# A decoder layer on eight cores: the steps around the second half's first norm in a new order, and that norm's Newton steps on GpSimd

## The chip, the cores and the metric

One Trainium2 chip, 8 cores. Each core computes one of the 8 batch elements; no data passes between cores. The metric is the device time of the slowest core, in microseconds.

## The reference

Per batch element, x and ctx are 512 tokens by 256 channels. Three residual parts, each followed by a layer norm without scale or offset:

```python
# 1: causal linear attention, 16 heads of 64, with a gate
q = elu(x @ w_q) + 1;  k = elu(x @ w_k) + 1;  gate = sigmoid(x @ w_gate)
out = (q . cumsum(k v)) / (q . cumsum(k) + 1e-6) * gate
x = layernorm(x + out @ w_out)
# 2: softmax attention onto ctx, 16 heads of 16
x = layernorm(x + softmax(qh kh^T / 4) vh @ W_o + b_o)
# 3: a product in the frequency domain of the channels
x = layernorm(x + real(ifft(fft(x) @ w_freq)) + bias)
```

## The kernel before

The kernel is written by hand, engine by engine: `@block.tensor`, `@block.scalar`, `@block.vector`, `@block.gpsimd` and `@block.sync` each hold one list of instructions, run in order, with semaphores between them. No scheduler moves anything. An engine whose next instruction waits does nothing else.

The 512 tokens are two halves of 256. Part 1 goes through 8 units (half, quad of heads), `for i in range(1, UNITS)`. Unit 7 is `LAST`. Its gated output leaves in three pieces of work: `turn_gated` (TensorE transposes it, L518, ScalarE's `whole_pair` copies it from PSUM as `gated_whole`), `out_project(LAST)` (L536) and the norm.

Part 2 goes through 32 steps, `STEPS`, group of four heads by tile of 128 keys, (grp, kt); four steps make a group, eight groups the two halves. For step n TensorE runs:

- `scores_by_key(n)` (L732): scores into two of the three banks PJ0, PJ1, T0, which ScalarE reads through an exponential (L1037), written to `probs`;
- `scores_by_query(k)` (L603), a "row unit": scores of another layout, only for the maxima. VectorE reduces each of its two banks (`row_maxima`, L1250). There are 32 row units, four for a group. Units 0 to 15 use the banks S0 and S1 alone, so each must wait until VectorE has reduced the one ahead of it; from unit 16 the banks are S0, S1 and T1, and the queries are those of the second half;
- `weigh(n - 1)` (L746): the values weighed by `probs`, summed in bank OA over a group;
- and, at the steps that a few tables name, something extra.

The extras, all in the loop `for n, (grp, kt) in enumerate(STEPS)` (TensorE, ScalarE and VectorE each have such a loop):

- `max_rows(g)` (L611, ScalarE L951, VectorE L1256): the maxima of group g, transposed and split into two parts. SP and GpSimd then send them by DMA into `qs` (`stack_maxima`, L293). Step 4g, the first of group g, waits until they have landed;
- the second half's first norm: `norm_statistics` on VectorE (L1192, L1178, L1183), then `scales`, a reciprocal square root by a seed and three Newton steps (L1204 to L1210, 11 instructions on 128x2 elements, each waiting for the one ahead of it), then `norm_first` on ScalarE (L936);
- `turn_x1` (L552, copied by ScalarE as `x1_whole`) and `project_queries` (L575) make the second half's queries. `high_queries` (ScalarE L923) and `low_queries` (VectorE L1239) split them in two parts, and `stack_queries` (L285) sends them by 3 DMAs on SP's and 3 on GpSimd's queue. Row unit 16, the first of the second half, waits for all six;
- `spectrum` (L706) and `mix_matrix` (L716): the matrix of part 3, in bank OB, ready early and needed late;
- `turn_back(g)` (L756): a finished group's sums, transposed into OB, which VectorE divides (`normalise`);
- `turn_tile` (L779) from step 24 on, for the output projection of the first half.

Where each stands is in tables of numbers (`ROWS_AT`, `MAXIMA_AT`, `TURN_X1` and so on). A bank is written again only when its readers have freed it (`claim`). Ahead of `turn_tile` at steps 24, 29 and at the end stands a wait of another kind:

```python
            def evacuated_last(*banks):
                for bank in banks:
                    pe.wait_ge(evacuated[bank], uses[bank])
```

It waits until the latest use of OB has been read. At step 24 that is `max_rows(7)`, issued just ahead, while what `turn_tile` reads is what `normalise` wrote from the last `turn_back`.

The queues of DMAs, in order: SP and GpSimd both send the maxima of groups 0, 1, 2, then the second half's queries, then the maxima of group 3 and on. So the queries' DMAs stand behind the maxima of group 2 on both.

Of the kernel before, what the change touches and what calls it, by code (L numbers as in the profile page):

```python
# [19 lines left out]
def decoder_kernel(nc, x, x_turned, ctx_turned, w_kv, w_vg, w_qk, w_out, w_qo, qk_bias, b_v, b_o, w_fold, f_bias,  # L20
# [16 lines left out]
    with ExitStack() as stack:  # L37
# [323 lines left out]
        def _(pool):  # L361
# [15 lines left out]

            stack_queries(pool, 0, 1)
# [15 lines left out]
        def _(pe):  # L394
# [262 lines left out]
            for i in range(1, UNITS):  # L657
# [151 lines left out]
            pe.wait_ge(filled, 8)  # L809
            for n, (grp, kt) in enumerate(STEPS):  # L810
# [16 lines left out]
                if n == TURN_GATED:
                    turn_gated(LAST, OB)
                if n == PROJECT_GATED:
                    out_project(LAST)  # L830
# [4 lines left out]
                if n == TURN_ATT:  # L835
                    evacuated_last(OB)
# [619 lines left out]
```

## Time and profile before

| what | us |
|---|---|
| median of 3 runs | 217.32 |
| lowest, highest | 215.93, 221.24 |
| the profiled execution | 216.65 |
| its span, slowest core (core 6) | 214.9 |
| spans of the eight cores | 211.2 to 214.9 |

The page and the trace are of core 6. The profiled execution's own time is 1.75 us above the span of its slowest core. PE is TensorE, PEld its weight loads, DVE VectorE, ACT ScalarE, POOL GpSimd, SP SyncE; a q behind a name is the engine's sequencer or queue. A timeline row gives start, duration, engine, line, operation, tiles out and in, the number of instructions, and in brackets how long the engine had been idle before it and what ended that. Rows of like instructions are merged, and matmuls in full fp32 count twice in the trace. A bracket names a line: L603 is `scores_by_query`. The time axis starts with the first instruction.

### The profile page before, as it was taken

To read this page: it belongs to the slowest core of one execution; us is meant where nothing else is said; L and a number is where in the kernel's file an instruction comes from. 1 tells how busy PE (TensorE), PEld (TensorE's weight loads), DVE (VectorE), ACT (ScalarE), POOL (GpSimd) and SP (SyncE) were. 2 spreads that over 40 slices of the span, in tenths; PEclk is the share of its full clock that TensorE was granted. 3 is DMA by queue.
4 is the path that set the end of the run, shared out by engine and by line. 5 is a ranking of instruction groups with operands and counts; after the bars stand their busy time and mean duration, and the time that the engine had idled before them with its cause. 6 is when DMAs were issued, how large, how long until landed. Compare 5 with 4: busy or idle time off the path is not lost.

```text
span 214.9 us, 3909 instructions; the slowest of 8 cores (211.2 to 214.9 us)
## 1 busy us (share of the span) xinstructions
PE 189.4 (88%) x1488; PEld 141.3 (66%) x1488; DVE 141.9 (66%) x340; ACT 104.4 (49%) x211; POOL 22.0 (10%) x40
## 2 busy tenths in 40 slices
PE   0499999999999999999998988698898997989960
PEld 0497998998878989888767945355453443556750
DVE  1258698968398588644956888657377996263383
ACT  3287556636345432542322063535647876568132
POOL 8400000000000000050000101015104111000000
PEclk9999999999999999999999999669999999699999
DMA  5999976369600000072000000006300000000002
GB/s 80 305 174 207 296 232 127 90 84 267 236 0 3 0 0 3 0 119 32 0 0 3 2 0 5 0 2 106 45 0 2 6 2 1 6 0 3 0 0 98
DMA packets 7102, 13.63 MB, mean 63 GB/s; under 512 B 1644, under 2 KB 2732, under 8 KB 7084
## 3 DMA queue, kind: packets, MB, share of 16 engines
q1 hardware_dynamic: 6012, 12.29, 22.2%
q0 software_dynamic: 928, 1.08, 4.4%
q8 instruction: 12, 0.20, 0.5%
q14 instruction: 6, 0.05, 0.1%
q10 hardware_dynamic: 144, 0.00, 0.0%
HBM read 9.57 MB, written 0.52 MB: 47 GB/s over the span
## 4 chain that ended last, share of the span: by engine, by line
PE 69%; DVE 12%; ACT 7%; DMA 6%; issue 3%; SPq 1%; ACTq 0%; DVEq 0%
PE ps_PJ L408 18%; PE ps_T L408 8%; PE ps_OA L746 6%; PE ps_S L603 4%; PE ps_OA L508 3%; DMA wqk_lo<-raw 3%; PE ps_S L461 3%; PE ps_PJ L732 3%; PE ps_OB L508 3%; DMA raw<-in_w_qk 3%; DVE rowmax L1250 3%; PE ps_OB L505 2%; ACT arena L1037 2%; PE ps_T L732 1%; PE ps_OB L756 1%
## 5 line engine op out<-in xcount | busy, mean ns | idle before, releaser
L1250 DVE TENSOR_REDUCE rowmax<-ps_S 128x1 f32<-128x512 f32 x53 | 34.5, 685 | 6.1 <-PE ps_S L603 5.3
L1037 ACT ACTIVATE arena<-ps_PJ 128x512 f32<-128x512 f32 x43 | 24.4, 593 | 17.2 <-PE ps_PJ L732 16.9
L408 PE MATMUL ps_PJ<-ta_hi,wqk_hi 128*128 128x256 f32 x64 | 20.4, 319 | 8.9 <-DVE wqk_lo L1102 8.5
L746 PE MATMUL ps_OA<-arena,v 128*32 128x256 f32 x256 | 21.8, 414 | 0.3 <-ACT arena L1016 0.3
L408 PEld LDWEIGHTS ps_PJ<-ta_hi,wqk_hi 128*128 128x128 f32 x64 | 13.1, 205 | 9.9 <-DVE wqk_lo L1102 8.7
L408 PE MATMUL ps_PJ<-ta_lo,wqk_hi 128*128 128x256 f32 x64 | 18.8, 294 | 0.0
L408 PE MATMUL ps_PJ<-ta_hi,wqk_lo 128*128 128x256 f32 x64 | 18.8, 294 | 0.0
L896 ACT ACTIVATE arena<-ps_PJ 128x512 f32<-128x512 f32 x16 | 9.6, 597 | 15.1 <-PE ps_PJ L408 15.0
L901 ACT ACTIVATE v<-ps_PJ 128x256 f32<-128x256 f32 x14 | 5.4, 385 | 20.7 <-PE ps_PJ L408 20.7
L1108 DVE SCALAR_TENSOR_TENSOR arena<-arena 128x512 f32<-128x512 f32 x16 | 11.1, 691 | 6.2 <-ACT arena L897 6.1
L1037 ACT ACTIVATE arena<-ps_T 128x512 f32<-128x512 f32 x21 | 12.5, 594 | 2.9 <-PE ps_T L732 2.8
L408 PEld LDWEIGHTS ps_PJ<-ta_lo,wqk_hi 128*128 128x128 f32 x64 | 13.2, 206 | 0.0
L408 PEld LDWEIGHTS ps_PJ<-ta_hi,wqk_lo 128*128 128x128 f32 x64 | 13.1, 204 | 0.0
L908 ACT ACTIVATE arena<-ps_T 128x512 f32<-128x512 f32 (+1 forms) x8 | 3.9, 492 | 16.6 <-PE ps_T L473 16.6
L408 PE MATMUL ps_PJ<-wvg_hi,ta_hi 128*128 128x512 f32 x28 | 11.7, 418 | 0.0
L408 PE MATMUL ps_PJ<-wvg_lo,ta_hi 128*128 128x512 f32 x28 | 11.1, 396 | 0.0
L408 PE MATMUL ps_PJ<-wvg_hi,ta_lo 128*128 128x512 f32 x28 | 11.0, 394 | 0.0
L1136 DVE TENSOR_TENSOR arena<-ps_S,ident_mask 128x512 f32<-128x512 f32 x16 | 10.3, 683 | 0.0
L285 POOL DMA_DIRECT2D wqk_hi<-raw x3 | 1.6, 545 | 84.4 <-ACT raw L923 84.4
L746 PEld LDWEIGHTS ps_OA<-arena,v 128*32 128x32 f32 x256 | 5.2, 110 | 7.6 <-issue 5.8
L897 ACT ACTIVATE arena<-ps_PJ 128x512 f32<-128x512 f32 x16 | 9.5, 593 | 0.0
L461 PE MATMUL ps_S<-arena 64*128 64x128 f32 x128 | 9.3, 285 | 0.0
(266 smaller groups left out, 479.8 us busy)
## 6 DMA issues: line engine op xcount, KB each, us to landing
raw<-in_w_vg SPq DMA_DIRECT2D x4, 512.0 KB, 14.4
raw<-in_w_qk SPq DMA_DIRECT2D x3, 512.0 KB, 15.9
raw<-in_w_out SPq DMA_DIRECT2D x4, 256.0 KB, 12.0
raw<-in_w_fold SPq DMA_DIRECT2D x2, 512.0 KB, 10.1
raw<-in_x_turned SPq DMA_DIRECT2D x2, 256.0 KB, 4.8
raw<-in_w_qk SPq DMA_DIRECT2D x2, 256.0 KB, 6.0
raw<-in_ctx_turned SPq DMA_DIRECT2D x1, 512.0 KB, 9.6
raw<-in_w_kv SPq DMA_DIRECT2D x2, 256.0 KB, 12.9
```

Of the source, the lines that this page charges most:

```text
L408: last = pe.matmul(out, lhs[i], rhs[j], start=start and n == 0, stop=stop and n == 2, skip_group_check=True)
L461: last = pe.matmul(ps[SB[h]][:, ch], k1[hd, i % 2, ch], q1[hd, i % 2, ch], start=True, stop=True)
L508: last = pe.matmul(o[:, h * V1:(h + 1) * V1], sT[:, h, ch], v1[:, i % 2, e, 2 * j + h, :], start=False, stop=True, skip_group_check=True)
L603: pe.matmul(ps[bank][:], qs[u][r, j, (t % 2) * P:(t % 2 + 1) * P], ks_of(j, r, slice(0, T)), start=True, stop=True).then_inc(full_dve[bank ...
L732: last = pe.matmul(ps[bank][:, jj * HALF:(jj + 1) * HALF], ks_of(2 * g + jj, r, slice(kt * P, (kt + 1) * P)), qs[u][r, 2 * g + jj, :], sta ...
L746: last = pe.matmul(ps[OA][32 * j:32 * j + 32, 0:HALF], v2[:, kt, 4 * (grp % 4) + j, :], probs[:, n % 2, 2 * m + jj, :], start=(kt == 0), s ...
L896: act.activation(e_part[:, side, :], ps[PJ[side]][:], ACT.Exp)
L897: act.activation(r_part[:, side, :], ps[PJ[side]][:], ACT.Relu).then_inc(elu_halves, 1)
L1037: act.activation(probs[:, n % 2, 2 * m:2 * m + 2, :], ps[bank][:].rearrange("p (h t) -> p h t", h=2), ACT.Exp, scale=QUERY_SCALE).then_inc ...
L1108: dve.scalar_tensor_tensor((q1, k1)[side][:, i % 2, :], e_part[:, side, :], 1.0, r_part[:, side, :], ALU.min, ALU.add).then_inc(evacuated[ ...
L1136: dve.tensor_tensor(sT[:, h, :].rearrange("p (c t) -> p c t", c=4), ps[SB[h]][:].rearrange("p (c t) -> p c t", c=4), causal.unsqueeze(1).t ...
L1250: dve.tensor_reduce(rowmax[:, 4 * u + j // 2, t % 2, at_col:at_col + 1], ps[bank][:], X, ALU.max).then_inc(evacuated[bank], 1)
```

## The change

The tables get a new order for steps 0 to 11, and some work moves out of its place:

- unit 7 (`LAST`) attends both its tiles one after the other, and `gated(7, 1)` on VectorE moves ahead of row unit 5;
- `turn_gated(LAST)` goes ahead of the loop, `out_project(LAST)` from step 2 to 0, the norm's statistics with it, `norm_first` from the end of step 3 to the end of step 2, `turn_x1` from 4 to 3, `project_queries` from 5 to 4;
- `max_rows(1)` from step 2 to 0; `spectrum` from step 7 to 0 and from bank OB to OA; `mix_matrix` from step 11 to 7; row units 7 to 19 move with the tables, unit 16 from step 9 to the end of step 8;
- the Newton steps leave VectorE. GpSimd has 15 instructions in the place of VectorE's 11, each but the last followed by a wait for itself, ahead of the maxima of group 2 in its queue;
- `evacuated_last(OB)` becomes `attention_turned(g)`, which waits for the reading of group g's own `turn_back`.

```diff
-        ROWS_AT = {0: 6, 1: 7, 2: 8, 3: 10, 4: 11, 5: 12, 6: 14, 7: 15, 9: 16, 10: 17, 11: 18,
-                   **{n: n + 8 for n in range(12, 24)}}
-        ROW_BESIDE_GATED, ROW_BESIDE_QUERIES, ROW_BESIDE_MIX = 9, 13, 19
-        MAXIMA_AT = {2: 1, 5: 2, 8: 3, 12: 4, 16: 5, 20: 6, 24: 7}
+        ROWS_AT = {0: 6, 1: 8, 2: 9, 3: 10, 4: 11, 5: 13, 6: 14, 7: 15, **{n: n + 8 for n in range(9, 24)}}
+        ROW_BESIDE_GATED, ROW_BESIDE_QUERIES, ROW_BEHIND = 7, 12, {8: 16}
+        MAXIMA_AT = {0: 1, 5: 2, 8: 3, 12: 4, 16: 5, 20: 6, 24: 7}
-        TURN_GATED, PROJECT_GATED, TURN_X1, PROJECT_QUERIES = 0, 2, 4, 5
-        SPECTRUM_AT, MIX_AT = 7, 11
+        PROJECT_GATED, TURN_X1, PROJECT_QUERIES = 0, 3, 4
+        SPECTRUM_AT, MIX_AT = 0, 7
...
+            def after(ins):
+                own[0] += 1
+                ins.then_inc(pool_done, 1)
+                pool.wait_ge(pool_done, own[0])
+            def scales(ts):
+                v, t, y = rs_v[:, ts], rs_t[:, ts], rs_y[:, ts]
+                pool.wait_ge(variance_summed, 1)
+                after(pool.tensor_scalar(y.bitcast(I32), v.bitcast(I32), -0.5, float(RSQRT_SEED), ALU.mult, ALU.add))
+                for _n in range(3):
+                    after(pool.tensor_tensor(t, y, y, ALU.mult))
+                    after(pool.tensor_tensor(t, t, v, ALU.mult))
+                    after(pool.tensor_scalar(t, t, -0.5, 1.5, ALU.mult, ALU.add))
+                    after(pool.tensor_tensor(y, t, y, ALU.mult))
+                after(pool.tensor_tensor(t, mv[:, ts, 0], y, ALU.mult))
+                pool.tensor_scalar(rs_m[:, ts], t, -1.0, None, ALU.mult).then_inc(scale_ready, 1)
...
-            for grp in range(3):
+            for grp in range(2):
                 stack_maxima(pool, grp, 1)
+            scales(slice(2, 4))
+            stack_maxima(pool, 2, 1)
...
+            def attention_turned(grp):
+                pe.wait_ge(evacuated[OB], turned_back[grp])
...
                 if n == TURN_ATT:
-                    evacuated_last(OB)
+                    attention_turned(3)
...
                 if n == PROJECT_GATED:
-                    row_maxima(ROW_BESIDE_GATED)
                     norm_statistics((1,), [(), [(T1, 0), (T1, C)]], False)
-                    scales((1,), False, True)
+                    dve.sem_inc(variance_summed, 1)
```

In the rows below, ps_PJ, ps_T, ps_S, ps_OA and ps_OB are PSUM banks; a name is without its number. First TensorE between the last projection of unit 6 and the norm's turning. Before, from step 1 on:

```order
L603 MATMUL ps_S<-ks_rest,wqk_hi 128x512 x2
L746 MATMUL ps_OA<-arena,v 32x256 x4
L611 MATMUL ps_OB<-ident_mask,rowmax 4x128 x2
L536 MATMUL ps_T<-raw,arena 128x256 x2
L603 MATMUL ps_S<-ks_rest,wqk_hi 128x512 x2
L536 MATMUL ps_T<-raw,arena 128x256 x2
L732 MATMUL ps_PJ<-wqk_hi,wx_hi 128x256 x4
L603 MATMUL ps_S<-ks_rest,wqk_hi 128x512 x2
L746 MATMUL ps_OA<-arena,v 32x256 x4
```

And now, from the last row unit of unit 7 on (every line number is higher by 19 to 25: L622 is `scores_by_query`, L751 `scores_by_key`, L555 the projection, L727 the spectrum):

```order
L622 MATMUL ps_S<-wx_lo,wqk_hi 128x512 x2
L537 MATMUL ps_OB<-ident_mask,arena 128x128 x4
L751 MATMUL ps_PJ<-wqk_hi,wx_hi 128x256 x4
L622 MATMUL ps_S<-wx_lo,wqk_hi 128x512 x2
L555 MATMUL ps_T<-raw,arena 128x256 x2
L622 MATMUL ps_S<-wx_lo,wqk_hi 128x512 x2
L555 MATMUL ps_T<-raw,arena 128x256 x2
L630 MATMUL ps_OB<-ident_mask,rowmax 4x128 x2
L727 MATMUL ps_OA<-raw 128x256 x4
```

The projection stands ahead of step 1, and the spectrum right behind it, between the projection and the turned norm (L571), which is three steps further on.

GpSimd from its first bias addition on, before and then now:

```order
L375 TENSOR_TENSOR acc<-acc,bo_rows 128x512
L293 DMA wqk_hi<-raw 1x2x256 x6
L285 DMA wqk_lo<-raw 16x8x256 x3
L375 TENSOR_TENSOR acc<-acc,bo_rows 128x512
```

```order
L376 TENSOR_TENSOR acc<-acc,bo_rows 128x512
L294 DMA wqk_hi<-raw 1x2x256 x4
L390 TENSOR_SCALAR rs_y<-rs_v 128x2
L392 TENSOR_TENSOR rs_t<-rs_y 128x2
L393 TENSOR_TENSOR rs_t<-rs_t,rs_v 128x2
L394 TENSOR_SCALAR rs_t<-rs_t 128x2
L395 TENSOR_TENSOR rs_y<-rs_t,rs_y 128x2
...
L396 TENSOR_TENSOR rs_t<-mv,rs_y 128x2
L397 TENSOR_SCALAR rs_m<-rs_t 128x2
L294 DMA wqk_hi<-raw 1x2x256 x2
L286 DMA wqk_lo<-raw 16x8x256 x3
```

The fifteen small instructions stand between the maxima of group 1 and those of group 2; the queries' three DMAs are behind both, as before.

TensorE from `mix_matrix` to row unit 16, now:

```order
L735 MATMUL ps_OB<-raw 128x256 x4
L751 MATMUL ps_PJ<-wqk_hi,ks_rest 128x256
L751 MATMUL ps_T<-wqk_hi,ks_rest 128x256
L751 MATMUL ps_PJ<-wqk_hi,ks_rest 128x256
L751 MATMUL ps_T<-wqk_hi,ks_rest 128x256
L765 MATMUL ps_OA<-arena,v 32x256 x4
L630 MATMUL ps_OB<-ident_mask,rowmax 4x128 x2
L622 MATMUL ps_T<-wx_hi,wqk_lo 128x512
L622 MATMUL ps_S<-wx_hi,wqk_lo 128x512
L751 MATMUL ps_PJ<-wqk_hi,ks_rest 128x256 x4
```

And before, at the same step:

```order
L611 MATMUL ps_OB<-ident_mask,rowmax 4x128 x2
L732 MATMUL ps_PJ<-wqk_hi,ks_rest 128x256 x4
L603 MATMUL ps_T<-wx_hi,wqk_lo 128x512
L603 MATMUL ps_S<-wx_hi,wqk_lo 128x512
```

Row unit 16, the one that reads the second half's queries (`wqk_lo`), has moved ahead of the scores of step 9.

## Rows read from the trace of the kernel before

**Rows 1.** The page: busy time, share of the span, instructions

```profile
PE 189.4 (88%) x1488; PEld 141.3 (66%) x1488; DVE 141.9 (66%) x340; ACT 104.4 (49%) x211; POOL 22.0 (10%) x40
```

**Rows 2.** Spans and mean granted clock of two cores

```profile
core 4: 211.4 us, clock 0.977
...
core 6: 214.9 us, clock 0.976
```

**Rows 3.** TensorE's waits from 112 us on: in total, times, longest

```profile
PE ps_S L603 <- DVE rowmax L1250: 2.5, 2, 2.0
...
PE ps_S L779 <- DVEq L1258: 1.3, 1, 1.3
PE ps_OB L518 <- DVE arena L1151: 0.8, 1, 0.8
PE ps_T L603 <- DMA wqk_lo<-raw: 0.7, 1, 0.7
...
PE ps_T L732 <- ACT arena L1037: 0.5, 2, 0.3
...
PE ps_T L732 <- DMA wqk_hi<-raw: 0.4, 1, 0.4
```

**Rows 4.** Busy time in three stretches; PEclk is the granted clock

```profile
134.00:136.30 2.30, 0.35 (x1) 0.18 (x1) 2.09 (x9) 0.97 (x2) 0.00 (x0) 1.00 0.00 0
136.30:143.20 6.90, 6.79 (x34) 3.42 (x33) 3.26 (x6) 3.57 (x8) 0.43 (x1) 0.51 0.00 0
...
184.20:187.50 3.30, 3.30 (x17) 2.07 (x18) 0.50 (x2) 1.32 (x3) 0.00 (x0) 0.50 0.03 5
```

**Rows 5.** Timeline: the norm, and TensorE behind its wait

```profile
131.89 0.75 DVE L1192 BATCH_NORM_STATS2 bn<-ps_T 128x6 f32<-128x256 f32 x2
...
133.16 0.17 DVE L1204 TENSOR_SCALAR rs_y<-rs_v 128x2 int32<-128x2 int32 x1
...
135.33 1.02 ACT L936 ACTIVATE acc<-ps_T,rs_m,rs_y 128x256 f32<-128x256 f32 x2 [2.07 <-DVE rs_m L1210]
...
137.26 1.08 PE L746 MATMUL ps_OA<-arena,v 128*32 128x256 f32 x8
```

**Rows 6.** Timeline: what GpSimd computes

```profile
3.16 0.19 POOL L365 MEMSET ones_row<- 1x128 f32 x1
3.41 0.10 POOL L365 MEMSET eps_col<- 128x1 f32 x1
3.57 0.19 POOL L365 MEMSET ones_pair<- 2x128 f32 x1
...
94.09 1.32 POOL L375 TENSOR_TENSOR acc<-acc,bo_rows 128x512 f32<-128x512 f32 x1
```

**Rows 7.** Timeline: TensorE's pieces at the full clock

```profile
149.29 1.99 PE L706 MATMUL ps_OB<-raw 128*128 128x256 f32 x8
...
154.77 0.38 PE L732 MATMUL ps_T<-wqk_hi,ks_rest 50*128 50x256 f32 x1
...
155.11 0.39 PE L603 MATMUL ps_S<-wx_hi,wqk_lo 48*128 48x512 f32 x1
...
155.45 0.64 PE L746 MATMUL ps_OA<-arena,v 128*32 128x256 f32 x8
156.02 0.44 PE L756 MATMUL ps_OB<-ident_mask,arena 128*128 128x128 f32 x2
```

**Rows 8.** Timeline: from group 2's maxima to the second half's first row unit

```profile
141.48 0.59 PE L611 MATMUL ps_OB<-ident_mask,rowmax 128*4 128x128 f32 x2
...
142.77 1.11 POOL L293 DMA_DIRECT2D wqk_hi<-raw  x2 [11.62 <-ACT raw L951]
...
145.94 0.88 DVE L1239 SCALAR_TENSOR_TENSOR raw<-ps_T,qk_col,raw 128x256 fp32r<-128x256 f32 x2 [0.65 <-ACT raw L923]
...
146.20 1.62 POOL L285 DMA_DIRECT2D wqk_lo<-raw  x3 [2.32 <-ACT raw L923]
...
153.77 0.47 PE L603 MATMUL ps_T<-wx_hi,wqk_lo 48*128 48x512 f32 x1 [0.65 <-DMA wqk_lo<-raw]
```

More of the change, by code:

```diff
@@ L172, in decoder_kernel @@
         filled = sem("filled")
+        variance_summed = sem("variance_summed")
+        pool_done = sem("pool_done")
         (XTA, QK0A, QK0B, VG0, CTX, KEY, VALUE, QK1, VG1, OUT0, QK2, VG2, OUT1, QK3, VG3, OUT2, XTB, OUT3,
@@ L376, in add_bias @@
                                    ).then_inc(biased, 1)
+            own = [0]
+            def after(ins):
[13 more added lines that the diff above has]
+                pool.tensor_scalar(rs_m[:, ts], t, -1.0, None, ALU.mult).then_inc(scale_ready, 1)
             stack_queries(pool, 0, 1)
             add_bias(0)
-            for grp in range(3):
+            for grp in range(2):
                 stack_maxima(pool, grp, 1)
+            scales(slice(2, 4))
+            stack_maxima(pool, 2, 1)
             stack_queries(pool, 1, 1)
@@ L400, in claim @@
                 uses[bank] += 1
-            def evacuated_last(*banks):
-                for bank in banks:
-                    pe.wait_ge(evacuated[bank], uses[bank])
             def three(out, lhs, rhs, start, stop):
@@ L682, in _ @@
                     attend(i, 0)
+                    attend(i, 1)
                     add_input()
@@ L698, in _ @@
                     scores_by_query(5)
-                attend(i, 1)
+                else:
+                    attend(i, 1)
             def spectrum():
-                claim(OB)
+                claim(OA)
                 for b in range(NC):
                     for a in range(NC):
-                        last = pe.matmul(ps[OB][:, b * C:(b + 1) * C], folds[:, a, b * P:(b + 1) * P], waves[:, a, :],
+                        last = pe.matmul(ps[OA][:, b * C:(b + 1) * C], folds[:, a, b * P:(b + 1) * P], waves[:, a, :],
                                          start=(a == b == 0), stop=(a == 1), skip_group_check=True)
-                last.then_inc(full_act[OB], 1)
+                last.then_inc(full_act[OA], 1)
             def mix_matrix():
@@ L754, in turn_back @@
                 claim(OB)
+                turned_back[grp] = uses[OB]
                 for i in range(2):
@@ L809, in _ @@
             pe.wait_ge(filled, 8)
+            turn_gated(LAST, OB)
             for n, (grp, kt) in enumerate(STEPS):
@@ L818, in _ @@
                     weigh(n - 1)
-                if n == SPECTRUM_AT:
-                    spectrum()
+                if n == PROJECT_GATED:
+                    out_project(LAST)
                 if n in TURN_STEPS:
@@ L824, in _ @@
                     max_rows(MAXIMA_AT[n], OB)
+                if n in ROW_BEHIND:
+                    scores_by_query(ROW_BEHIND[n])
+                if n == SPECTRUM_AT:
+                    spectrum()
                 if n == MIX_AT:
                     mix_matrix()
[L827 to L830, printed above, removed]
                 if n == TURN_X1:
@@ L1004, in spectrum @@
                 wait_low(act, OUT1)
-                full(OB)
-                act.activation(specT.rearrange("p k c -> p (k c)"), ps[OB][:], ACT.Copy).then_inc(evacuated[OB], 1)
+                full(OA)
+                act.activation(specT.rearrange("p k c -> p (k c)"), ps[OA][:], ACT.Copy).then_inc(evacuated[OA], 1)
             def mix_matrix():
@@ L1031, in norm @@
                 act.drain().then_inc(evacuated[bank], 1)
+            whole_pair(OB, gated_whole)
             for n, (grp, kt) in enumerate(STEPS):
@@ L1044, in _ @@
                     max_rows(MAXIMA_AT[n], OB)
+                if n == SPECTRUM_AT:
+                    spectrum()
                 if n == MIX_AT:
                     mix_matrix()
-                if n == TURN_GATED:
-                    whole_pair(OB, gated_whole)
                 if n == TURN_X1 - 1:
@@ L1326, in _ @@
                     gated(i, 0)
+                    gated(i, 1).then_inc(og_ready, 1)
                 if i == NORM_IN:
@@ L1339, in _ @@
                     row_maxima(5)
-                gated(i, 1).then_inc(og_ready, 1)
+                else:
+                    gated(i, 1).then_inc(og_ready, 1)
                 if i == XTB_IN:
```

15 lines of the change are left out of this document (7 added, 8 removed).

## The prediction

> **What bounds the kernel now.** I read the page first: TensorE is busy for 189.4 us, 88% of the span, and VectorE for 66% [rows 1]. An order cannot shorten the matmuls, so what can go is TensorE's idle time and what it runs at the lower clock. The table of who waited for whom, from 112 us on, lists the idle time [rows 3]: 2.5 us in two waits of a row unit (L603) for VectorE's maxima, one of them 2.0; 1.3 at L779, the wait on the latest use of OB at step 24; 0.8 at L518, the turning of the last gated output; 0.7 and 0.4 for DMAs; 0.3 once for ScalarE.
>
> The 2.0 is the norm. VectorE begins its statistics at 131.89 and the Newton steps at 133.16, and only when they are through may ScalarE norm, from 135.33 [rows 5]. Row unit 11 stands meanwhile in TensorE's list with its banks not reduced. The windows show what follows [rows 4]: from 134.0 to 136.3 TensorE is busy for 0.35 of 2.30 us; from 136.3 to 143.2 it is busy throughout, at a granted clock of 0.51, which is 1.2 GHz in place of 2.4. There eight matmuls of L746 take 1.08 us [rows 5], at the full clock 0.64 [rows 7]. So 6.9 us hold what would take 6.9 x 0.64 / 1.08 = 4.1, and the slow stretch costs 2.8. Behind the wait of step 24 a second one follows, 3.3 us at 0.50 [rows 4], which costs 3.3 x 0.41 = 1.35.
>
> **What the new order removes.** Laid beside the list of waits:
> - the 0.8 at L518: it waited for `gated(7, 1)`, which VectorE now runs ahead of row unit 5;
> - the wait on group 1's maxima, 0.4: they now leave three steps earlier;
> - the norm's 2.0, and the other 0.5 of that row; 0.7 at row unit 16; 0.3 for ScalarE behind the copies of `mix_matrix`. The last three go here and come back changed below.
> Together 0.8 + 0.4 + 2.5 + 0.7 + 0.3 = 4.7 us. With the slow stretch, 2.8, that is 7.5 us.
>
> **What it adds up to step 3.** `attend(7, 1)` comes before TensorE's input addition and waits for a state that VectorE is still summing: 0.35, estimated. Row unit 7 stands between the projection's halves, and `max_rows(1)` right behind waits for its reduction: 0.3. Both are small because a reduced pair of banks takes VectorE 1.3 us and a half projection TensorE 1.1.
>
> **The Newton steps on GpSimd.** In the new order the projection ends, then `max_rows(1)` is transposed (0.4), copied and split (about 1.0, VectorE being in the queue behind it), and the statistics run, 133.16 - 131.89 = 1.27 [rows 5]: GpSimd can begin 2.8 us after the projection. It has 15 dependent instructions, then ScalarE norms, 1.02, with a hand-over on each side, together 1.3. So the norm is there 4.1 + 15 c after the projection, c being one instruction with its wait. TensorE has in that time the maxima's transpose 0.4, the spectrum 1.99, and three steps of 0.34 + 0.34 + 0.57 (the starts at 154.77, 155.11, 155.45 and 156.02 [rows 7]) with some 0.2 each for reductions: 0.4 + 2.0 + 3 x 1.4 = 6.6, to 6.85 with the row unit's hand-overs. The stall at `turn_x1` is 15 c - 2.6.
>
> GpSimd has computed nothing this small on read operands in the trace of before. From below: the memset of eps_col begins at 3.41 and its successor, which waits for it, at 3.57: c = 0.16, stall 0. From above: the addition of 128x512, 1.32 us [rows 6], would make 20 us of fifteen. The two memsets of 128 elements in a row are 0.25 apart (3.16 to 3.41), and two elements are far nearer to them than to 512. I take c = 0.25: 3.75 us, a stall of 1.1 us. On VectorE a like step is 0.2, (135.33 - 133.16) / 11 [rows 5], and there are 11, not 15.
>
> On this price the Trainium skill speaks. "GPSIMD Engine Reference", section "Elementwise — side-by-side cycle accounting", puts a two-input instruction at about 2.5 cycles of 1.2 GHz for an element. By that, as an estimate, 512 elements are 1.07 us of the 1.32 above, 0.25 is left as the fixed part, and with a hand-over of 0.06 c would be 0.31 and the stall 2.0. The trace shows no such instruction, so it decides neither; that stall is the first rival below.
>
> **The new wait at row unit 16.** This is the part that the change does not seem to provide for. The queries are projected one step earlier, but their DMAs stand behind the maxima of group 2 on both queues, and these are still made at step 5. Before, GpSimd was free of them at 142.77 + 1.11 = 143.9, 2.0 us after the transpose L611 ended (141.9), and waited for the queries until 146.20; row unit 16 could start 7.57 us after that, at 153.77 [rows 8]. Now the queries are there first and wait. VectorE's part of `max_rows(2)` stands behind `low_queries` (0.88 [rows 8]) and row unit 13's reductions, which moves GpSimd's end from 2.0 to about 2.5 after L611. So row unit 16 can start 2.5 + 7.6 = 10.1 us after L611 has ended.
>
> What TensorE has from there: step 6's scores 0.34, a wait of 1.2 for the reductions that `low_queries` held up (0.5 of it was there before), row unit 14 0.45; `weigh`, `turn_back`, scores, row unit, `weigh`: 0.57 + 0.4 + 0.34 + 0.45 + 0.57 = 2.3; `mix_matrix`, which is of the spectrum's shape [rows 7], 2.1; scores 0.34, `weigh` 0.57, a wait of 0.4 for ScalarE's two copies of the mix, `max_rows(3)` 0.4: 1.7. Sum 8.1. The wait is 10.1 - 8.1 = 2.0 us, in the place of 0.7, and behind it stand `weigh(8)` and the scores of step 9, so ScalarE runs dry too.
>
> Added in all: 0.35 + 0.3 + 1.1 + 1.2 + 0.4 + 2.0 = 5.35 us at most; of the 1.2 and the 0.4 the steps' own slack takes some 0.8, so 4.5. Against the 4.7 removed, the idle time of this stretch stays as it is. What goes is the slow stretch of 2.8. But a stall of 2.0 at row unit 16 is what came ahead of that one [rows 3, 4], so I let TensorE fall to 1.2 GHz behind it again: 2.8 back, zero in all up to step 12.
>
> **Step 24.** The wait of 1.3 us [rows 3] was for `max_rows(7)`, which `turn_tile` does not read. Now it waits for group 3's turning, done long before. ScalarE's exponentials bind 0.2 later, so 1.1 is won, and the slow stretch behind, 1.35, goes with it: the gaps that are left there are ScalarE's 0.2.
>
> **The sum.** 216.65, the profiled execution's own time (span 214.9 and 1.75 around it), less 4.7 and 2.8, plus 4.5 and 2.8, less 1.1 and 1.35: 214.0 us. The median of the three runs is 217.32, 0.7 above the profiled one; I stay with the profiled one's scale. Without the slow stretches' give and take the forecast moves by 1.5, so its own range is 212.5 to 215.6.
>
> **The rivals.**
> 1. *GpSimd is the bound (the slower side).* From c = 0.30 the stall at `turn_x1` is 1.9 us or more, as long as the norm's was, and ScalarE is held at `norm_first` with TensorE behind it. Then there is a slow stretch there as well: 214.0 + 0.8 + 2.8 = 217.6 at c = 0.30, and at c = 0.45, 219.9. It is slower than before from c = 0.30 on, and by over 2% only from about 0.53. For it: 15 instructions replace 11 on an engine of which even a one-element memset costs 0.16; against it: no row shows one above 0.25 at this size.
> 2. *No slow stretch behind row unit 16.* The wait is split, or ends sooner because both queues begin at once: 214.0 - 2.8 = 211.2. For it: cores 4 and 6 have the same mean clock, 0.977 and 0.976, and spans 3.5 us apart [rows 2], so where slow stretches lie, and what they cost, differs between cores. Against it: the slowest core sets the time.
> 3. *The wait at row unit 16 isn't there*, since transfers that start together land in less than 7.6 us: also 2.0 less, 209.2.
> 4. *The step 24 gain is void*, ScalarE being late with the exponentials: 216.4.
>
> **How the numbers follow.** The forecast 0.42, rival 1 0.22, rival 2 0.22, rival 3 0.06, rival 4 0.08. About 2% (4.3 us) is what a measurement of this kernel can tell from no change, so faster begins below 212.3 and slower above 221. Faster: rivals 2 and 3 and the low edge of the forecast, 0.31; slower: the far part of rival 1, 0.04; within: 0.65. The range 210.5 to 218.5 leaves out rival 3, and rival 1 from c = 0.36 on.
>
> **What would show it.** The fifteen GpSimd instructions, start to start (0.25 each); TensorE's wait at L571, `turn_x1` (1.1), and at the first L622 that reads `wqk_lo` (2.0, ended by a DMA); the granted clock behind each; no wait at L804 of step 24 and 1.00 as its clock. The forecast is wrong in its ground if GpSimd's chain takes over 5 us, or if row unit 16 waits for less than 1 us.

## The result, and the profile after

The kernel after takes 221.84 us (median of 4 runs, 221.04 to 223.64), the kernel before, run beside it, 218.45 (215.93 to 221.24). The ratio is 1.029, with an interval from 1.018 to 1.041: slower, where 214.0 and a range up to 218.5 were forecast. Its lower end is under 2%, so that it is slower is sure, and that it is slower by over 2% is not. The profiled execution took 221.04 us. In some executions of any kernel on eight cores one half of the cores is some per cent longer at a lower clock; the ratios in this document are kept free of that as far as there were other executions, the medians are over all of them, and so the two need not agree and one ratio below is missing.

The cores first. This view of the kernel after gives span and mean granted clock:

```profile
core: us from the first to the last instruction, mean granted TensorE clock
core 0: 219.2 us, clock 0.931
core 1: 219.1 us, clock 0.936
core 2: 215.6 us, clock 0.968
core 3: 216.0 us, clock 0.947
core 4: 215.2 us, clock 0.967
core 5: 214.9 us, clock 0.955
core 6: 213.2 us, clock 0.958
core 7: 211.3 us, clock 0.980
```

Before, the spans lay between 211.2 and 214.9 and the two clocks shown were 0.977 and 0.976 [rows 2]. Core 7 is where the forecast had all cores. Core 0 is 8 us longer, and its clock is 5% lower. That is no trait of core 0: in five further executions the lowest mean clock of a core was 0.909 to 0.936, and it stood on core 0, 2, 5 or 7. The page's first row says the same in another way:

```profile
PE 195.7 (89%) x1488; PEld 143.6 (65%) x1488; DVE 140.3 (64%) x329; ACT 104.4 (48%) x211; POOL 25.0 (11%) x55
```

The same 1488 matmuls, 6.3 us more busy [rows 1]. The span grew by 4.3, so TensorE's idle time fell, from 25.5 to 23.5 us. The loss is in busy time, and the windows below show it at the lower clock.

The waits behind it, core 7 from 112 to 190 us (engine, tile and line; what ended the wait; total, times, longest):

```profile
PE ps_T L622 <- DMA wqk_lo<-raw: 2.6, 1, 2.6
PE ps_T L571 <- ACTq L965: 1.5, 1, 1.5
...
PE ps_S L622 <- DVE rowmax L1275: 0.5, 1, 0.5
PE ps_OB L630 <- issue: 0.4, 1, 0.4
PE ps_OB L630 <- ACTq L1038: 0.3, 1, 0.3
```

L622 is now the line of row units, L571 `turn_x1`, L630 the transpose of `max_rows`, L751 `scores_by_key`, L765 `weigh`. Against [rows 3] the norm's 2.0 at a row unit, the 0.8 at the turning of the gated output and the 1.3 at step 24 are gone. Two are new: `turn_x1` waits 1.5 for the norm, and row unit 16 waits 2.6 for its DMAs, where it waited 0.7. The first comes from GpSimd, on core 0:

```profile
130.84 0.18 POOL L390 TENSOR_SCALAR rs_y<-rs_v 128x2 int32<-128x2 int32 x1 [0.71 <-DVEq L1384]
...
134.69 0.21 POOL L397 TENSOR_SCALAR rs_m<-rs_t 128x2 f32<-128x2 f32 x1
134.94 1.02 ACT L962 ACTIVATE acc<-ps_T,rs_m,rs_y 128x256 f32<-128x256 f32 x2 [1.85 <-POOL rs_m L397]
136.14 0.63 PE L571 MATMUL ps_T<-ident_mask,acc 128*128 128x128 f32 x4 [1.47 <-ACTq L965]
```

Fourteen starts in 134.69 - 130.84 = 3.85 us: 0.275 from one instruction to the next. The second is the queue, on core 7:

```profile
141.27 0.88 DVE L1264 SCALAR_TENSOR_TENSOR raw<-ps_T,qk_col,raw 128x256 fp32r<-128x256 f32 x2 [0.65 <-ACT raw L949]
141.68 0.38 PE L630 MATMUL ps_OB<-ident_mask,rowmax 128*4 128x128 f32 x2
142.49 2.14 SPq L294 DMA_DIRECT2D wqk_hi<-raw  x2
142.76 0.57 POOL L294 DMA_DIRECT2D wqk_hi<-raw  x1 [8.19 <-ACT raw L977]
144.34 0.53 POOL L294 DMA_DIRECT2D wqk_hi<-raw  x1 [1.01 <-DVEq L1284]
144.68 1.90 SPq L286 DMA_DIRECT2D wqk_lo<-raw  x3
144.86 1.62 POOL L286 DMA_DIRECT2D wqk_lo<-raw  x3
152.75 0.79 PE L622 MATMUL ps_T<-wx_hi,wqk_lo 48*128 48x512 f32 x1 [2.60 <-DMA wqk_lo<-raw]
```

`low_queries` (L1264) was through at 142.15 on VectorE, but the queries' DMAs (L286) leave only behind the maxima of group 2 (L294), at 144.7 and 144.9. From the end of L630 (142.06) to row unit 16 are 10.7 us; 10.1 were forecast. The wait is 2.3 to 2.6 us on six cores. On core 6 it is 0.8, with 0.8 for a reduction at the next row unit, and on core 1 only a wait of 1.5 for a reduction is left.

The time is lost behind this wait more than in it. The windows of cores 7 and 0, both over the same steps (busy us of each engine, then the granted clock):

```profile
151.80:158.60 6.80, 5.85 (x32) 2.72 (x32) 3.77 (x6) 2.17 (x4) 0.84 (x2) 0.50 0.02 4
158.60:170.00 11.40, 11.39 (x112) 5.23 (x110) 10.25 (x21) 9.06 (x19) 3.32 (x5) 1.00 0.01 3
```

```profile
137.80:144.60 6.80, 6.80 (x28) 3.55 (x24) 2.93 (x6) 2.58 (x7) 0.00 (x0) 0.50 0.00 0
...
162.00:166.00 4.00, 4.00 (x28) 1.25 (x26) 2.53 (x4) 2.37 (x5) 0.00 (x0) 0.50 0.00 0
166.00:170.00 4.00, 4.00 (x30) 1.83 (x28) 2.15 (x5) 2.47 (x6) 2.30 (x3) 0.50 0.01 2
170.00:175.30 5.30, 5.30 (x38) 2.11 (x30) 3.44 (x8) 2.43 (x5) 0.00 (x0) 0.50 0.00 0
175.30:179.00 3.70, 3.70 (x36) 1.62 (x32) 3.06 (x6) 2.82 (x6) 1.03 (x2) 1.00 0.04 7
```

The first fence is core 7, the second core 0. Core 7 is back at 1.00 (2.4 GHz) 6.8 us after the clock fell. Core 0 stays at 0.50 (1.2 GHz) from 154.8 to 175.3, 20.5 us, with TensorE busy in all of 162 to 175.3; and it had a first slow stretch of 6.8 us behind the stall at `turn_x1`. Two stretches, 27.3 us, against the two of 6.9 and 3.3 on the core shown before [rows 4]. At the 0.41 that the prediction worked out from [rows 5, 7], the 17.1 us more at 0.50 cost 7.0, near the 6.3 that TensorE is longer busy. Over the eight cores the stretch behind row unit 16 lasts 20.5, 20.5, 6.8, 10.2, 6.8, 10.2, 13.7 and 6.8 us. Five cores have another of 6.8 or 10.2 us right behind `turn_x1`, and cores 1 and 6 one of 6.8 and 3.4 from 146.5 and 144.2. The length of the wait does not set the length of the stretch: core 1, with 1.5 us of wait, has 20.5, and core 7, with 2.6, has 6.8.

### The profile page after: what moved, and what is told of

Same layout as the page of the kernel before. It is cut to its first block, busy times and chain, and to the rows that moved or that the text cites. A ratio compares the mean times of both kernels' runs of the same rounds, so it can differ in the third digit from the quotient of the medians.

```text
span 219.2 us, 3914 instructions; the slowest of 8 cores (211.3 to 219.2 us)
## 1 busy us (share of the span) xinstructions
PE 195.7 (89%) x1488; PEld 143.6 (65%) x1488; DVE 140.3 (64%) x329; ACT 104.4 (48%) x211; POOL 25.0 (11%) x55
## 4 chain that ended last, share of the span: by engine, by line
PE 65%; DVE 12%; DMA 8%; ACT 7%; issue 3%; POOL 2%; SPq 1%; DVEq 0%; ACTq 0%
PE ps_PJ L427 15%; PE ps_T L427 8%; PE ps_OA L765 6%; DMA wqk_lo<-raw 5%; DMA raw<-in_w_vg 4%; PE ps_S L622 3%; PE ps_PJ L751 3%; PE ps_S L480 3%; PE ps_OB L527 3%; PE ps_OA L527 3%; DVE rowmax L1275 2%; PE ps_OB L524 2%; PE ps_T L751 2%; PE ps_T L594 2%; DVE tb_lo L1115 1%
## 5 line engine op out<-in xcount | busy, mean ns | idle before, releaser
L1275 DVE TENSOR_REDUCE rowmax<-ps_S 128x1 f32<-128x512 f32 x53 | 34.3, 684 | 11.2 <-PE ps_S L622 10.2
L1064 ACT ACTIVATE arena<-ps_PJ 128x512 f32<-128x512 f32 x43 | 24.5, 596 | 13.2 <-PE ps_PJ L751 12.8
L765 PE MATMUL ps_OA<-arena,v 128*32 128x256 f32 x256 | 24.3, 457 | 0.4 <-ACT arena L1042 0.3
L922 ACT ACTIVATE arena<-ps_PJ 128x512 f32<-128x512 f32 x16 | 9.5, 595 | 14.5 <-PE ps_PJ L427 14.4
L765 PEld LDWEIGHTS ps_OA<-arena,v 128*32 128x32 f32 x256 | 5.5, 116 | 9.0 <-issue 7.4
L286 POOL DMA_DIRECT2D wqk_hi<-raw x3 | 1.6, 543 | 83.6 <-ACT raw L949 83.6
L1161 DVE TENSOR_TENSOR arena<-ps_S,ident_mask 128x512 f32<-128x512 f32 x16 | 10.2, 681 | 0.0
L1275 DVE TENSOR_REDUCE rowmax<-ps_T 128x1 f32<-128x512 f32 x11 | 7.5, 686 | 3.6 <-PE ps_T L622 3.4
L294 POOL DMA_DIRECT2D wqk_hi<-raw x8 | 4.2, 525 | 48.9 <-ACT raw L977 47.8
```

Of the source, the lines that this page charges most:

```text
L765: last = pe.matmul(ps[OA][32 * j:32 * j + 32, 0:HALF], v2[:, kt, 4 * (grp % 4) + j, :], probs[:, n % 2, 2 * m + jj, :], start=(kt == 0), s ...
L922: act.activation(e_part[:, side, :], ps[PJ[side]][:], ACT.Exp)
L1064: act.activation(probs[:, n % 2, 2 * m:2 * m + 2, :], ps[bank][:].rearrange("p (h t) -> p h t", h=2), ACT.Exp, scale=QUERY_SCALE).then_inc ...
L1161: dve.tensor_tensor(sT[:, h, :].rearrange("p (c t) -> p c t", c=4), ps[SB[h]][:].rearrange("p (c t) -> p c t", c=4), causal.unsqueeze(1).t ...
L1275: dve.tensor_reduce(rowmax[:, 4 * u + j // 2, t % 2, at_col:at_col + 1], ps[bank][:], X, ALU.max).then_inc(evacuated[bank], 1)
```

## The experiments

Three theories were set against each other. W: the wait at row unit 16 is the loss. G: GpSimd's chain with its stall at `turn_x1` is. S: which matmuls stand behind a wait decides for how long the clock stays at 0.50; in the kernel after, `mix_matrix` and `spectrum`, two blocks of matmuls of 128x128 by 256 columns ("full" below), stand ahead of the wait, and behind it, but for two short transposes in `turn_back`, is only thin work (48 or 50 partitions, or 32 columns of weights), where before the slow stretch met `turn_x1` and `project_queries`, and `mix_matrix` stood at step 11. Each kernel was timed in three rounds beside the kernel before, and the slow stretches are those of its profiled execution. The times, with what each is against the kernel before:

| kernel | median us (range) | of before | ratio (interval) |
|---|---|---|---|
| after | 221.84 (221.04-223.64) | 218.45 | 1.029 (1.018-1.041) |
| a_queue | 222.05 (221.19-223.66) | 217.14 | 1.023 (1.017-1.028) |
| a_dve | 222.93 (219.43-226.46) | 217.14 | 1.025 (1.016-1.034) |
| a_full | 219.69 (217.96-221.53) | 217.14 | 1.008 (1.005-1.011) |
| b_step24 | 215.11 (214.58-215.53) | 217.14 | 0.989 (0.985-0.993) |
| a_thin9 | 226.13 (225.78-230.07) | 217.06 | 1.041 (1.039-1.044) |
| a_mix11 | 221.81 (220.35-237.40) | 217.06 | 1.020 (1.015-1.024) |
| a_x1late | 217.86 (214.43-220.52) | 217.06 | 1.013 (1.008-1.018) |
| c_late | 214.33 (213.43-215.69) | 217.06 | 0.988 (0.983-0.993) |
| b_pool | 217.53 (216.43-220.60) | 216.93 | 1.003 (1.000-1.006) |
| c_row9 | 209.96 (209.65-211.52) | 216.93 | 0.970 (0.965-0.975) |
| c_spec7 | 214.17 (212.44-214.79) | 216.93 | 0.987 (0.981-0.992) |
| c_late_dve | 219.69 (218.94-234.36) | 216.93 | 1.012 (1.007-1.017) |
| a_row9 | 224.46 (222.21-226.36) | 218.71 | none given |
| c_row9_dve | 215.05 (214.37-215.32) | 218.71 | 0.988 (0.982-0.993) |

**The parts of the change alone.** `b_step24` is the kernel before with only the three waits on OB changed.

Its other two places are changed alike.

```diff
...
-                    evacuated_last(OB)
+                    attention_turned(3)
...
```

> The kernel before, with only the three waits on OB's latest use changed into waits for the group's own turning. Every theory: the wait of 1.3 us at step 24 and the slow stretch of 3.4 us near 184 us go, 1.1 + 1.35 us less, 214 to 215.5, a ratio of 0.985 to 0.995. If the slow stretch merely moves elsewhere, the ratio is 0.995 to 1.005.

It came as expected: no wait at step 24, no slow stretch at 183, ratio 0.989. (Six cores have a second slow stretch of 3.4 us from 146 to 150, which before showed on core 0 alone; the gain is there all the same.)

`b_pool` is the kernel before with only the Newton steps moved.

> The kernel before, with only the Newton steps moved to GpSimd. The statistics still end at step 2 and turn_x1 still stands at step 4. The norm's wait moves from row unit 11 (2.0 us, VectorE) to turn_x1, where it is 2 to 3 us: GpSimd's 15 x 0.27 = 4.1 us take 1.9 longer than VectorE's 2.2, and the reductions run beside them. Theory E (the engine of the Newton steps is nearly worth nothing, it is what stands ahead of the wait that counts): a ratio of 0.995 to 1.01. Theory G (GpSimd is a loss by itself): 1.01 to 1.02.

```profile
PE ps_T L576 <- ACTq L963: 2.9, 1, 2.9
PE ps_S L803 <- DVEq L1282: 1.3, 1, 1.3
```

The norm's wait is 2.9 at `turn_x1` (L576) in place of 2.0 at a row unit, and the time is the same: 1.003. So theory E of that run holds, in the old order.

`a_dve` is the kernel after with VectorE's Newton steps, the new order alone.

```diff
...
-                    dve.sem_inc(variance_summed, 1)
+                    scales((1,), False, True)
...
```

> The kernel after, with the Newton steps back on VectorE: the new order alone. Theory W: the stall at turn_x1 falls below 0.8 us (11 instructions of 0.2 in place of 15 of 0.27, 1.9 us less) and its slow stretch goes on most cores, but the wait at row unit 16 stays at 2 us or more, since TensorE comes there earlier than before, and with it the long stretch at 0.50; 218 to 221. Theory G: 213 to 216, the long stretches behind step 8 gone or at 6.8 us. Theory S: as W.

```profile
PE ps_T L620 <- DMA wqk_lo<-raw: 2.3, 1, 2.3
PE ps_S L620 <- DVE rowmax L1273: 2.1, 2, 1.5
```

The time fell in no theory's range: 222.9. The stall at `turn_x1` did go, but VectorE's 2.2 us of Newton steps now hold up the reduction that row unit 9 needs, and that wait is 1.5 as well, with a slow stretch behind it on all cores. So in this order GpSimd is neither the loss nor a gain beside VectorE. What a stall of 1.5 us costs, this run can't say, since it has one too.

**The wait at row unit 16.** `a_queue` sends the queries ahead of the maxima on both queues.

```diff
...
             scales(slice(2, 4))
-            stack_maxima(pool, 2, 1)
             stack_queries(pool, 1, 1)
+            stack_maxima(pool, 2, 1)
...
```

> The kernel after, with the second half's queries sent ahead of the maxima of group 2 on both queues. Theory W (the loss is TensorE's wait of 2.4 us at row unit 16, and the long stretch at a granted clock of 0.50 behind it): the wait at the L622 that reads wqk_lo falls below 0.8 us; a wait for group 2's maxima may come at step 8, up to 1 us; no stretch of 10 us or more at 0.50 behind step 8; time 213 to 216, that is 0.97 to 0.99 of before. Theory G (the loss is the stall of 1.5 us at turn_x1 behind GpSimd's Newton steps): that stall and its slow stretch of 6.8 us stay and the time stays within 1.5 us of after's, 219 to 222. Theory S (the clock is low behind step 8 whatever ends the wait, since only thin matmuls are left there): the wait goes, the long slow stretches stay, 218 to 220.

This decided nothing: the wait did not go, it moved. On core 4 TensorE now waits 0.96 at step 8 for the maxima and 1.26 at the row unit behind, for a reduction that stands in VectorE's list behind `max_rows(3)`; stretches of 20.5 us are there on cores 3 and 4.

**What stands behind the wait.** `a_full` adds eight 128x128 matmuls, as the trace counts them (four in the code), at step 10, `a_thin9` nine of a row unit's in the same place.

```diff
                 claim(OB)
+                if grp == 1:
+                    full_work()
```

`full_work` is `spectrum`'s loop once more, into OB. In `a_thin9` its place is taken by

```diff
+                r = rows_of(0, STACK)
+                for k in range(9):
+                    pe.matmul(ps[OB][:], qs[0][r, 0, 0:P], ks_of(0, r, slice(0, T)), start=True, stop=True)
```

> The kernel after, with eight more 128x128 matmuls (a second spectrum, its result overwritten) ahead of the transposes at step 10, 2.0 us of TensorE at the full clock. Theory S (thin matmuls let the clock stay low, full ones bring it back): the slow stretches of 10 to 20 us behind row unit 16 shrink to 6.8 or less on all cores and the time is that of after less 1 to 4 us, 217 to 220, though 2 us of work are added. Theory W: the stretches keep their lengths of 6.8 to 20.5 and the time is 2 to 4 us longer than after, 223 to 226.

> The kernel after, with nine more matmuls of 48 partitions by 512 columns (a row unit's scores, overwritten) ahead of the transposes at step 10, 1.9 us of TensorE at the full clock: the same added time as a_full had, but thin. Theory S (which work stands behind the wait decides how long the clock stays at 0.50): stretches of 10 us and more behind step 8 stay on several cores, and the time is that of after and 2 to 4 us, 223 to 226. Rival (any added work, or the shift that it brings, is as good as the full matmuls): stretches of 10 or less, 219 to 220.5, as a_full.

Core 1 of `a_full`, then core 1 of `a_thin9`; the added work begins at 160.86 and at 159.68:

```profile
160.00:163.00 3.00, 3.00 (x15) 1.91 (x12) 1.25 (x2) 0.62 (x2) 0.00 (x0) 0.64 0.00 0
163.00:166.00 3.00, 3.00 (x33) 1.53 (x31) 2.10 (x5) 1.68 (x4) 0.00 (x0) 1.00 0.00 0
```

```profile
163.00:166.00 3.00, 3.00 (x15) 1.38 (x17) 0.80 (x3) 0.73 (x2) 0.00 (x0) 0.50 0.00 0
...
170.00:180.00 10.00, 10.00 (x64) 4.02 (x60) 6.27 (x12) 5.21 (x11) 2.47 (x4) 0.50 0.01 2
```

With the full matmuls the clock is back at 1.00 before 163. With the thin ones it stays at 0.50 until 181, 27.3 us in all, though TensorE is busy throughout in both. Over the cores the stretch behind row unit 16 lasts 3.4 to 10.2 us in the one (6.8 was expected at most), with none on core 7, and 13.7 to 30.7 in the other. In `a_full` it ends 1.2 to 4.6 us after the added matmuls begin, on all seven cores that have it. Over all executions on record the lowest mean clock of a core is 0.951 to 0.962 in `a_full` and 0.897 to 0.918 in `a_thin9`. `a_full` does 2 us more work than after and is faster, 1.008 against 1.029; `a_thin9` is slower, 1.041, at the upper end of its range. The two additions are not equal in length (2.61 us and 4.21, as they ran), which accounts for 1.6 of the 6.4 us between them. S holds as to how long the clock stays down. One rival stays: the added full matmuls are also in full fp32, the added thin ones in fp32r, and no run separates the shape from the number format.

`a_mix11` puts `mix_matrix` back to step 11 and adds nothing.

```diff
-        SPECTRUM_AT, MIX_AT = 0, 7
+        SPECTRUM_AT, MIX_AT = 0, 11
```

> The kernel after, with mix_matrix at step 11 again, as before, and nothing added. Theory S: the wait at row unit 16 grows from 2.4 to 4.4 us, since mix_matrix (2.0) does not stand ahead of it any more, but the full matmuls behind it end the slow stretch: none over 10.2 us, and the time is that of a_full or less, 217.5 to 220, below after although the idle time is 2 us longer. Rival (the waits alone set the time): 2 us more idle and the same work, 222 to 224.

S's forecast missed here, in time and lengths: the wait grew as expected, to 4.6 to 4.9 us on cores 2, 5, 6 and 7 (2.9 to 3.4 on the others), but the slow stretches lasted 10.2 to 17.1 us, and the time, 221.8, is after's. On cores 0, 1, 3 and 4 the stretch began at 145.0 to 146.2, before the long wait. Steps 6 to 10 of this kernel have no full matmul at all. What ended the stretches is another matter. Core 7, `mix_matrix` and the windows from it on:

```profile
164.46 3.31 PE L735 MATMUL ps_OB<-raw 128*128 128x256 f32 x8
```

```profile
164.40:167.20 2.80, 2.80 (x11) 2.21 (x8) 0.45 (x1) 0.00 (x0) 0.00 (x0) 0.51 0.00 0
167.20:175.00 7.80, 7.22 (x68) 3.36 (x67) 5.37 (x11) 5.78 (x12) 2.30 (x3) 1.00 0.01 1
```

On seven of eight cores the clock came back 1.3 to 2.8 us after `mix_matrix` began, however long it had been down; on core 3 it was back 1.3 us before. That is S's mechanism, with a size that its forecast did not count: the clock fell early, and the full work stood some 15 us behind on four cores.

**The stall at `turn_x1`.** `a_x1late` moves it away.

```diff
...
-        PROJECT_GATED, TURN_X1, PROJECT_QUERIES = 0, 3, 4
+        PROJECT_GATED, TURN_X1, PROJECT_QUERIES = 0, 4, 5
...
```

> The kernel after, with turn_x1 at step 4 and project_queries at step 5, a step later each. The stall at turn_x1 falls from 1.5 to 0.1 to 0.4 us; on most cores the slow stretch of 6.8 us that followed it goes, and GpSimd's Newton steps cost nothing. The wait at row unit 16 grows by 1.4 to about 3.5 to 4 us, as the queries are ready a step later, and the long stretches behind it stay. Theory S: 219 to 222. Theory G (GpSimd's stall and its slow stretch are the loss): 215 to 217.

```profile
core 1: 207.8 us, clock 0.995
core 2: 209.5 us, clock 0.971
...
core 4: 212.6 us, clock 0.954
...
core 6: 207.1 us, clock 0.992
```

By the medians 4.0 us less than after, by the ratios 3.5; the six times spread over 6 us, and the quotient of the medians against before is 1.004 where the ratio is 1.013. The 1.5 of the stall and the 2.8 of its slow stretch would be of that size, but the wait at row unit 16 changed too, so they are not measured alone. My expectation for row unit 16 was wrong in sign. Its wait fell: on seven cores it is 0.7 to 0.9 for the DMAs, with 0.8 for a reduction at the next unit. The queries, one step later, still reach the queues in time, since the maxima of step 5 stand ahead of them anyway; but `project_queries` (2.3 us) now stands behind those maxima in TensorE's list and covers their way. The early projection had won nothing there. Where 3.4 us or nothing was slow, cores end at 207.1 to 208.0; where 10.2 or 17.1 were, at 209.5 to 212.6. S and G both had part of it.

**Both waits together.** `c_row9` is `a_x1late` with row units 16 to 19 up to a step later; `a_row9` is after with only that, and this is its diff (in `a_x1late` and `c_row9` row units 12 and 13 have changed places too).

```diff
-        ROWS_AT = {0: 6, 1: 8, 2: 9, 3: 10, 4: 11, 5: 13, 6: 14, 7: 15, **{n: n + 8 for n in range(9, 24)}}
-        ROW_BESIDE_GATED, ROW_BESIDE_QUERIES, ROW_BEHIND = 7, 12, {8: 16}
+        ROWS_AT = {0: 6, 1: 8, 2: 9, 3: 10, 4: 11, 5: 13, 6: 14, 7: 15, 9: 16, 10: 17, 11: 18,
+                   **{n: n + 8 for n in range(12, 24)}}
+        ROW_BESIDE_GATED, ROW_BESIDE_QUERIES, ROW_BEHIND = 7, 12, {11: 19}
```

> The kernel a_x1late, with row units 16 to 18 at steps 9 to 11 and row unit 19 behind step 11: no full matmul stands behind step 7, and no wait over 0.8 us is left from there to step 12. Theory S (thin matmuls alone let the clock fall and hold it there): slow stretches of 3.4 to 17 us still begin between 145 and 160 us, on several cores, without a wait of 1 us ahead of them; 213 to 217. Theory W (the waits bring the slow stretches): none there, clocks of 0.99 on all cores, 208 to 211.

```profile
core 0: 204.9 us, clock 0.997
core 1: 207.9 us, clock 0.996
...
die 0 (median of its cores): 206.1 us, clock 0.996
die 1 (median of its cores): 206.0 us, clock 0.991
```

```profile
140.58 1.62 POOL L287 DMA_DIRECT2D wqk_lo<-raw  x3 [1.54 <-ACT raw L950]
148.13 0.50 PE L623 MATMUL ps_T<-wx_hi,wqk_lo 48*128 48x512 f32 x1
```

This is `c_row9`: cores, then its queries' DMAs on GpSimd and row unit 16 on core 0. 209.96 us, ratio 0.970: 3% faster than before, 5% faster than after. Theory W's forecast was right in this one: six cores have no slow stretch between 110 us and the last norms, two have one of 3.4. The thin steps from 9 on run at 1.00 where the clock is up when they begin. From the first issue on GpSimd to row unit 16 are still 7.55 us, but TensorE's matmuls have work until then.

> The kernel after, with only row units 16 to 19 a step later (16 to 18 at steps 9 to 11, 19 behind step 11); turn_x1 stays at step 3 with its stall of 1.5 us. If the wait at row unit 16 is what starts the long stretches: the wait falls from 2.4 to about 1 us or less, the stretches behind it are 3.4 to 6.8 us or absent, 215 to 218. If both waits were one chain (the stall at turn_x1, which leaves the clock at 0.50 until 142, holds it down behind step 8 too): the stretches of 10 us and more stay on several cores and the time stays at 219 to 221; the two fixes then count only together.

224.5 us lies in neither range, and is above after's 221.8. The wait did not fall to 1 us or less either: row unit 16 waited 1.6 to 1.8 us for its DMAs on six of eight cores, less than in after, and the stretches behind it lasted up to 27.3. That they stay, as the second reading had it, holds on cores 2, 3 and 6. Its reason does not: core 6 has no slow stretch behind `turn_x1` and one of 20.5 behind row unit 16, and core 5 has the first and only 3.4 of the second. Of core 3, where the wait was 1.7, and core 1, where there was none, these are the windows:

```profile
155.30:182.40 27.10, 27.10 (x162) 11.18 (x162) 17.10 (x32) 12.37 (x24) 3.33 (x5) 0.50 0.01 2
```

```profile
155.30:175.00 19.70, 19.37 (x182) 8.89 (x178) 18.56 (x35) 14.53 (x31) 4.36 (x7) 1.00 0.02 3
```

The steps of this stretch are thin, but for `turn_back`'s transposes, and TensorE is busy in 100% and 98% of it: once at 0.50 for 27 us, once at 1.00. Their spans are 221.3 and 211.5.

**What the engine of the Newton steps is worth.** `c_late` is `a_x1late` with row units 16 to 19 and `mix_matrix` where the kernel before had them; `c_spec7` moves its `spectrum` back to step 7 as well.

> turn_x1 and project_queries a step later (4, 5), row unit 16 at step 9 and mix_matrix at step 11 with row unit 19 in it, as before; the early gated output, the early projection, spectrum at step 0, GpSimd's Newton steps and the own wait at step 24 stay. Theory S: no stall and no slow stretch at turn_x1, a wait of 2.7 us at row unit 16 (0.7 before, and spectrum's 2.0 no longer ahead of it), a slow stretch of 3.4 to 6.8 us behind it and none longer: 211 to 214. If the slow stretches stay long, 216 to 219.

> The kernel c_late, with spectrum at step 7 in bank OB, as before, in place of step 0. A stall of 1.5 to 2 us at turn_x1 (the spectrum does not stand ahead of it), and the wait at row unit 16 is below 1 us. Theory S: the spectrum's full matmuls stand behind the stall and mix_matrix behind row unit 16, so the slow stretches are at most 6.8 us each; 213 to 216. Rival (only the waits' sum counts, and it is the same as in c_late): within 0.5% of c_late, with stretches as long as there.

Both took 214.2 to 214.3. For `c_late` that is 0.3 above its range, and the detail was wrong: the wait at row unit 16 is 0.7 to 2.5 us, and all cores have a stretch of 10.2 to 17.1. On all of them it ends during `mix_matrix` at step 11 or within 1.7 us behind it. On core 2 the clock fell at 143.6, with a wait of 0.48 and none longer in the ten microseconds ahead, and stayed down for 13.7 us:

```profile
139.50:143.80 4.30, 3.72 (x26) 1.87 (x24) 3.48 (x9) 2.90 (x6) 2.74 (x5) 0.98 0.38 81
143.80:157.00 13.20, 12.51 (x71) 5.30 (x70) 6.03 (x12) 5.05 (x10) 1.54 (x3) 0.50 0.30 36
```

In `c_row9` `mix_matrix` stands at step 7, and the same wait of 0.49 brought a fall on only two cores, for 3.4 us. In `c_spec7` the stall is 1.5, but at row unit 9, not at `turn_x1`: the spectrum at step 0 had also covered VectorE's statistics. Its slow stretch of 3.4 to 10.2 us, where 6.8 was S's limit, is the only one; row unit 16 waits 0.4 to 0.7. The time, within 0.5% of `c_late`'s, is also what the rival forecast, and only the stretches, shorter than there, speak against it.

The two best orders were run with VectorE's Newton steps too, by `a_dve`'s edit.

> The kernel c_late, with the Newton steps on VectorE. Theory E: VectorE's 11 steps of 0.2 us hold up the reductions and bring a wait of 1.5 us at a row unit of step 1 or 2, where c_late has none; 1.5 to 4 us slower than c_late, 215.5 to 218. Here GpSimd is worth its longer chain. Rival (no matter which engine): within 0.5% of c_late.

> The kernel c_row9, with the Newton steps on VectorE. Theory E: as in c_late_dve, VectorE's Newton steps hold up the reductions, a wait of 1.5 us comes at a row unit of step 1 or 2 with a slow stretch of 3.4 to 6.8 us behind it; 4 to 6 us slower than c_row9, 213.5 to 216. GpSimd is then worth 2% in this order, and nothing in the order of after, where a_dve and after have the same waits in other places. Rival: within 1 us of c_row9.

```profile
PE ps_S L621 <- DVE rowmax L1274: 2.0, 2, 1.5
```

That row is of `c_row9_dve`, core 0: the wait of 1.5 at row unit 9 is there, and a slow stretch of 3.4 to 10.2 behind it. 219.69 against 214.33, more than the 1.5 to 4 us expected, and 215.05 against 209.96; by the ratios 2.4% and 1.8%. GpSimd is worth 4 to 5 us in these two orders, which cover its chain, and nothing in the two where the chain ends in a stall.

## Why the prediction was wrong

The waits were sized well; what the clock does behind them was not.

- **The waits removed (4.7) and step 24 (1.1 + 1.35).** Right. Those of [rows 3] that it named are gone or came back as it said, and `b_step24` measured the last part alone, 2.0 us of median against 2.45.
- **The waits added (5.35 at most).** On core 7: 0.36 before `max_rows(1)` (0.3 forecast), 1.49 at `turn_x1` (1.1), 0.54 at row unit 14 (1.2), 0.30 for the mix copies (0.4), 2.60 at row unit 16 (2.0), and none in `attend` (0.35): 5.3 in all, where the sum took 4.5, after 0.8 for the slack of the steps. c was 0.275, not 0.25, which is 0.4 of the stall. The Trainium skill's "GPSIMD Engine Reference", section "Elementwise — side-by-side cycle accounting", gives about 2.6 cycles for an element of a two-input instruction, where the prediction took 2.5 and came to 0.31 and a stall of 2.0. With 2.6, as an estimate, 512 elements are 1.11 of the 1.32 us, c is 0.27 and the stall 1.5. The trace agrees with that: 0.275 and 1.5.
- **"Then there is a slow stretch there as well", from a stall of 1.9 us on.** This was rival 1's condition, and the forecast kept the 1.1 us stall free of one. It failed: behind 1.5 came one of 6.8 or 10.2 us on five of eight cores. Without the stall, in `a_x1late`, the kernel is 3.5 to 4.0 us faster, though its wait at row unit 16 is shorter too.
- **"2.8 back" behind row unit 16.** The term that failed most. It took the length of the stretch, 6.9 us, from the one behind the norm, with `turn_x1` and `project_queries` in it, and did not ask which matmuls follow row unit 16. There it lasted up to 20.5 us; full matmuls put behind it cut it to 10.2 or less, thin ones did not (`a_full`, `a_thin9`). 13.6 us more at 0.41 are 5.6 us on the core that sets the time. Rival 2 spoke of cores that differ, but counted it as a chance to gain, and the kernel's time is that of the core with the longest stretch.
- **The sum.** With 2.8 for the stretch at `turn_x1` and 5.6 for the longer one, 214.0 becomes 222.4; the profiled execution took 221.04. Core 7, which has one stretch of 6.8, has a span of 211.3, beside the forecast's 214.0 - 1.75 = 212.3: the forecast fits the core on which its assumption on the clock held.

Three things stay open. Why like waits and the same thin work leave the clock down for 6.8 us on one core and 20.5 on the next was not found; what the runs show is that full matmuls end such a stretch (`a_full`, `a_mix11`, `c_late`). Whether it is their shape or their number format (fp32 against fp32r) that does it is not separated. And what brings the clock down is not settled: it fell behind a wait of 0.5 us on seven cores of `c_late`, and on only two of `c_row9`, whose `mix_matrix` comes some 2 us behind that wait.

## What to carry to other kernels

Count a wait of TensorE twice: its own length, and what is run at half the clock behind it; and read for the second which matmuls follow, in the order that will be, not in the one that is. In this kernel an order that moved the large matmuls ahead of a wait took away what brings the clock back, and the best order of all, `c_row9`, had no wait of over 0.5 us there. On eight cores, price such a stretch by the longest that any core shows. And when an operation is moved to be early, ask what it waits for in its queue: projecting the queries a step earlier won nothing, since their DMAs stood behind the maxima, and it took away what covered those.

## What the runs showed of the hardware

TensorE stayed at a granted clock of 0.50 while busy without a gap, for 27.1 us (`a_row9`, core 3). The Trainium skill's "TensorE: Matmul & The Clock Gate", section "What's actually happening", ties the half clock to an idle engine and the full clock to a busy one; the measurement differs, and decides. In the same kernel, core 1 ran these steps at 1.00. Under full matmuls such stretches ended: the clock was back 1.2 to 4.6 us after they began on seven cores of `a_full`, and 1.3 to 2.8 us on seven of `a_mix11`. The clock also fell with no wait over 0.48 us ahead of it (`c_late`, core 2). GpSimd's dependent instructions on 128x2 elements take 0.18 to 0.21 us each, and 0.275 from one start to the next, for one input and for two alike, against 0.20 on VectorE.
